# Entries of two expert stages and the retention stage: the order of statistics, weight splits and waits

**Profiler page.** How to read it: one execution, slowest core, us unless ns; L and a number is a source line. 1 busy time by engine, 2 the same in 40 slices (tenths; PEclk the granted TensorE clock), 3 DMA queues, 4 the chain that set the end, 5 groups by cost and what they waited for, 6 DMA issues and landing times. The chain is left out here.

```text
span 2816.9 us, 40780 instructions
## 1 busy us (share of the span) xinstructions
PE 2165.6 (77%) x15418; PEld 1334.0 (47%) x15418; DVE 1571.9 (56%) x2680; ACT 1327.2 (47%) x2252; POOL 332.4 (12%) x368
## 2 busy tenths in 40 slices
PE   2988788873788888871699933665349999999998
PEld 1655556652222321221588832444226666666665
DVE  3655455558878778715477745877453334333332
ACT  1554354542377717750466622544124545454443
POOL 3000000002000600003100032344400000000000
PEclk9999999996589969985799975766559999999999
DMA  4010101300000000001677731000020000000000
GB/s 117 1 37 1 37 1 36 120 20 3 0 1 1 1 0 1 1 2 47 201 237 237 233 111 44 1 1 1 1 61 31 1 31 30 31 25 6 31 1 31
DMA packets 117818, 125.02 MB, mean 44 GB/s; under 512 B 33353, under 2 KB 95247, under 8 KB 117519
## 3 DMA queue, kind: packets, MB, share of 16 engines
q1 hardware_dynamic: 105104, 103.83, 12.2%
q0 software_dynamic: 3840, 10.49, 1.3%
q10 hardware_dynamic: 8704, 8.39, 0.9%
HBM read 99.62 MB, written 23.07 MB: 44 GB/s over the span
## 5 line engine op out<-in xcount | busy, mean ns | idle before, releaser
L1506 ACT ACTIVATE moe_hf<-moe_pH,moe_b 128x512 f32<-128x512 f32 x256 | 174.2, 680 | 361.4 <-PE moe_pH L1638 361.3
L1001 DVE TENSOR_REDUCE attn_qa<-attn_pair 128x1 f16<-128x1024 f32 x256 | 303.9, 1223 | 67.6 <-PE attn_pair L1225 66.7
L904 ACT ACTIVATE attn_arena<-attn_spare 128x512 f32<-128x512 f32 x512 | 269.5, 605 | 95.0 <-PE attn_spare L1252 94.7
L1594 DVE TENSOR_TENSOR moe_hlo<-moe_hf,moe_hhi 128x512 f16<-128x512 f32 x256 | 177.0, 692 | 192.8 <-ACT moe_hhi L1515 191.5
L1653 PE MATMUL moe_pY<-moe_e_lo,moe_hhi 128*128 128x256 f16 x1024 | 279.1, 273 | 0.0
L1654 PE MATMUL moe_pY<-moe_e_hi,moe_hlo 128*128 128x256 f16 x1024 | 279.1, 273 | 0.0
L1651 PE MATMUL moe_pY<-moe_e_hi,moe_hhi 128*128 128x256 f16 x1024 | 279.1, 273 | 0.0
L1636 PE MATMUL moe_pH<-moe_xhi,moe_e_hi 128*128 128x512 f16 x512 | 196.9, 385 | 29.1 <-issue 9.8
L1225 PE MATMUL attn_pair<-attn_kT,attn_qT 64*128 64x512 f16 x512 | 185.8, 455 | 23.6 <-DVE attn_qa L1001 12.9
L1581 DVE SCALAR_TENSOR_TENSOR X<-moe_pY,moe_we,X 128x256 f32<-128x256 f32 x128 | 53.1, 477 | 260.5 <-PE moe_pY L1654 260.5
L1637 PE MATMUL moe_pH<-moe_xlo,moe_e_hi 128*128 128x512 f16 x512 | 196.3, 383 | 0.0
(11 more groups left out here) (391 smaller groups left out, 4919.3 us busy)
## 6 DMA issues: line engine op xcount, KB each, us to landing
moe_up_raw<-in_L_ffn_w_gate_proj SPq DMA_DIRECT2D x32, 512.0 KB, 5.1
moe_up_raw<-in_L_ffn_w_up_proj SPq DMA_DIRECT2D x32, 512.0 KB, 6.4
moe_dn_raw<-in_L_ffn_w_down_proj SPq DMA_DIRECT2D x32, 512.0 KB, 3.7
moe_e_raw<-in_L_ffn_W SPq DMA_DIRECT2D x16, 1024.0 KB
trunk_w_raw<-in_L_tok_w SPq DMA_DIRECT2D x10, 1024.0 KB
rows_x<-trunk_zeros SPq DMA_DIRECT2D x8, 1024.0 KB, 11.1
moe_xr<-rows_x SPq DMA_DIRECT2D x32, 256.0 KB, 6.5
rows_y<-moe_yo ACTq DMA_DIRECT2D x32, 256.0 KB, 6.0
```

The source lines that it names most:

```text
L904: act.activation(prob[:, n % NP, :], bank[4 + n % NS], ACT.Exp).then_inc(m["exp_done"], 1)
L1001: dve.tensor_reduce(qa[:, t, h, MX, 0:1], slot("max", i, u)[:], AX.XY, ALU.max, negate=True).then_inc(m["mx_done"], 1)
L1506: act.activation(hf[:, f % NH, :], pH[:, f % 2, :], ACT.Relu, scale=1.0 / WS, bias=b1[:, bass.ds(i * 2 + e, 1), f]).then_inc(m["hf_done"], 1)
L1594: dve.tensor_tensor(hlo[:, n, f, :], hf[:, f % NH, :], hhi[:, n, f, :], ALU.subtract).then_inc(m["hlo_done"], 1)
```

**Old kernel.**

| what (profile of the kernel before) | us |
|---|---|
| busy: TensorE, VectorE, ScalarE, GpSimd | 2165.6, 1571.9, 1327.2, 332.4 |
| routed entry: first instruction, logits read | 1262.94, 1295.90 |
| retention entry: first instruction, first product | 1701.67, 1741.40 |
| gated entry: first instruction, first product | 2041.05, 2094.58 |
| TensorE busy, granted clock in 1262.9 to 1315.0 | 11.15, 0.50 |
| the same in 1701.5 to 1746.0 | 15.21, 0.50 |
| the same in 2041.0 to 2097.5 | 13.47, 0.50 |
| one group: statistics, aggregates (VectorE) | 1.40, 0.38 |
| one group: variance, root (GpSimd) | 0.23, 1.04 |
| one group: normalizing (VectorE), transposes (TensorE) | 1.38, 1.97 |
| one group: high part (ScalarE), low part (VectorE) | 1.08, 1.28 |
| retention weights: 12 transposes, high, low part | 3.44, 1.91, 2.29 |
| bias of the gated experts, three steps (VectorE) | 2.44, 2.44, 2.28 |

**Computes.**

```python
def _layernorm(x):            # over the last axis, no scale or shift
    ...
# L0_ffn: softmax gate, the best 2 of 16 experts per token
probs = jax.nn.softmax(x @ w_gate, axis=-1)
topk_vals, topk_idx = jax.lax.top_k(probs, K)
routing_weights = topk_vals / jnp.sum(topk_vals, axis=-1, keepdims=True)
for e in range(E):
    we = jnp.sum(jnp.where(topk_idx == e, routing_weights, 0.0), axis=-1)
    out = out + we[:, None] * (((x @ w_up_proj[e]) * jax.nn.silu(x @ w_gate_proj[e])) @ w_down_proj[e])
# L1_attn: retention, 16 heads of 16
Q, K, V = (jnp.einsum('bsd,hud->bshu', x, W) for W in (WQ, WK, WV))
R = jnp.einsum('bhij,bjhd->bihd', jnp.einsum('bihd,bjhd->bhij', xpos(Q), xpos(K)) * D[None], V)
y = group_norm(R.reshape(b, s, d), gamma, beta, h) @ WO
# L1_ffn: 8 experts, each weighted by its sigmoid gate where that is over 0.5
probs = jax.nn.sigmoid(x_flat @ Wg + bg)
weights = probs * (probs > 0.5)
h = jax.nn.relu(jnp.einsum('td,edh->eth', x_flat, W1) + b1[:, None, :])
expert_out = jnp.einsum('eth,ehd->etd', h, W2) + b2[:, None, :]
combined = jnp.einsum('te,etd->td', weights, expert_out)
...
h = h + stage(_layernorm(h))   # for each of the three
```

**Patch.** In all three stages the statistics get buffers for all 16 tiles, and VectorE takes those of the four groups first, without awaiting constants. In the routed stage the transposed tokens get a second PSUM buffer (`turned_x`) and two buffers of high and low parts, and group g+1 is transposed ahead of the gate product of group g. In retention the weights' transposes, copies and splits move behind the tokens on each engine, and GpSimd's memsets of `qa`, `ka` and `qT` behind the roots. In the gated stage the first expert's weights are loaded ahead of the small operands and split after the tokens; on VectorE their low parts come between the logits and the gate's end. TensorE awaits gate and biases ahead of the first output product rather than ahead of the first up product.

```diff
# gated experts
+            load(0)
             with nc.allow_non_contiguous_dma(reason="small parameters"):
...
-            load(0)
             sp.wait_ge(m["wlo_done"], NG)
...
-            for q in range(NG):
-                split_hi((16 * NWD,), 0, q)
-            act.wait_ge(m["g_in"], 16)
-            act.activation(g_hi[:], g_raw[:], ACT.Copy, scale=WS).then_inc(m["g_split"], 1)
             for g in range(NG):
                 act.wait_ge(m["turned"], g + 1)
...
+                if g == 0:
+                    act.wait_ge(m["g_in"], 16)
+                    act.activation(g_hi[:], g_raw[:], ACT.Copy, scale=WS).then_inc(m["g_split"], 1)
+            for q in range(NG):
+                split_hi((16 * NWD,), 0, q)
...
-            dve.wait_ge(m["consts"], 4)
+            for g in range(NG):
+                layer_stats(dve, passed, X[:, four(g), :], stats[:, four(g)], mv[:, four(g)], m["st"], g).then_inc(m["mvd"], 1)
             for g in range(NG + 1):
                 if g < NG:
-                    layer_stats(dve, passed, X[:, g * GT:(g + 1) * GT, :], stats, mv, m["st"], g).then_inc(m["mvd"], 1)
                     dve.wait_ge(m["rs"], g + 1)
...
-            for q in range(NG):
-                split_lo(q + 1, 0, q)
...
             dve.tensor_tensor(logit[:], logit[:], bg[:].unsqueeze(1).to_broadcast([P, NT, E]), ALU.add).then_inc(m["pre_w"], 1)
+            for q in range(NG):
+                split_lo(q + 1, 0, q)
             dve.wait_ge(m["asteps"], 1)
...
-            pe.wait_ge(m["pre_w"], 1)
-            pe.wait_ge(m["bias_done"], 1)
-
             def body(i, last):
...
                     if k:
                         pe.wait_ge(m["y_added"], seen(i, k, 2))
+                    else:
+                        pe.wait_ge(m["pre_w"], 1)
+                        pe.wait_ge(m["bias_done"], 1)
# routed experts
+        turned_x = [pT[:], pH[0][:].rearrange("p n u t -> p n (u t)")]
...
+            for g in range(NG):
+                layer_stats(dve, passed[2], X[:, four(g), :], stats[:, four(g)], mv[:, four(g)], m["st"], g).then_inc(m["mvd"], 1)
             dve.wait_ge(m["g_split"], 1)
...
+            turn_x(0)
+            for g in range(NG):
+                if g + 1 < NG:
+                    turn_x(g + 1)
                 pe.wait_ge(m["xlo_done"], g + 1)
# retention
-            dve.wait_ge(w_ready, 1)
-            dve.scalar_tensor_tensor(out=wTlo[:], in0=wT[:], scalar=WS, in1=wThi[:], op0=ALU.mult, op1=ALU.subtract).then_inc(w_ready, 1)
-            dve.wait_ge(consts, 4)
-            dve.wait_ge(c_in, 16 * 9)
+            for g in range(NG):
+                layer_stats(dve, passed, X[:, four(g), :], stats[:, four(g)], mv[:, four(g)], m["stx"], g).then_inc(m["mvd"], 1)
...
+            dve.wait_ge(w_ready, 1)
+            dve.scalar_tensor_tensor(out=wTlo[:], in0=wT[:], scalar=WS, in1=wThi[:], op0=ALU.mult, op1=ALU.subtract).then_inc(w_ready, 1)
+            dve.wait_ge(consts, 4)
+            dve.wait_ge(c_in, 16 * 9)
```

More of the change, by code:

```diff
@@ L1392, in gated_experts @@
         bg = s.sb("bg", [P, E])
[L1393 to L1396, removed]
+        stats = s.sb("stats", [P, NT, 6])
+        mv = s.sb("mv", [P, NT, 2])
+        var = s.sb("var", [P, NT])
+        rstd = s.sb("rstd", [P, NT])
         mhalf = s.sb("mhalf", [P, GT])
@@ L1433, in loop, with four @@
             body(E // 2 - 1, True)
+        def four(g):
+            return slice(g * GT, (g + 1) * GT)
         @block.sync
@@ L1472, in _ @@
                 wait_apart(pool, passed, m["mvd"], g + 1)
-                pool.tensor_scalar(var[:], mv[:, :, 1], EPS, None, ALU.add).then_inc(m["va"], 1)
+                pool.tensor_scalar(var[:, four(g)], mv[:, four(g), 1], EPS, None, ALU.add).then_inc(m["va"], 1)
                 pool.wait_ge(m["va"], g + 1)
-                pool.tensor_tensor(rstd[:], var[:], mhalf[:], ALU.pow).then_inc(m["rs"], 1)
+                pool.tensor_tensor(rstd[:, four(g)], var[:, four(g)], mhalf[:], ALU.pow).then_inc(m["rs"], 1)
         @block.scalar
@@ L1535, in _ @@
                         dve.wait_ge(m["turned"], g - 1)
-                    norm_group(dve, X[:, g * GT:(g + 1) * GT, :], mv, rstd, xn[:, g % 2]).then_inc(m["xn_done"], 1)
+                    norm_group(dve, X[:, four(g), :], mv[:, four(g)], rstd[:, four(g)], xn[:, g % 2]).then_inc(m["xn_done"], 1)
                 if g:
@@ L1543, in _ @@
                     ins.then_inc(m["xlo_done"], 1)
-            for q in range(NG):
-                split_lo(q + 1, 0, q)
-            dve.wait_ge(m["g_split"], 1)
-            dve.scalar_tensor_tensor(out=g_lo[:], in0=g_raw[:], scalar=WS, in1=g_hi[:], op0=ALU.mult,
-                                     op1=ALU.subtract).then_inc(m["g_split"], 1)
+                if g == 2:
+                    dve.wait_ge(m["g_split"], 1)
+                    dve.scalar_tensor_tensor(out=g_lo[:], in0=g_raw[:], scalar=WS, in1=g_hi[:], op0=ALU.mult,
+                                             op1=ALU.subtract).then_inc(m["g_split"], 1)
+            dve.wait_ge(m["consts"], 4)
             count = [0]
@@ L1705, in routed_experts @@
         back = s.sb("back", [P, NT, D])
-        xhi = s.sb("xhi", [P, KD, GN], F16)
-        xlo = s.sb("xlo", [P, KD, GN], F16)
+        xhi = s.sb("xhi", [P, 2, KD, GN], F16)
+        xlo = s.sb("xlo", [P, 2, KD, GN], F16)
         logit = s.sb("logit", [P, NT, E])
@@ L1843, in _ @@
                 act.wait_ge(m["turned"], g + 1)
-                if g:
-                    act.wait_ge(m["logits"], g)
+                if g >= 2:
+                    act.wait_ge(m["logits"], g - 1)
                 for c in range(KD):
-                    ins = act.activation(xhi[:, c, :], pT[:, c, :], ACT.Copy)
+                    ins = act.activation(xhi[:, g % 2, c, :], turned_x[g % 2][:, c, :], ACT.Copy)
                 ins.then_inc(m["xhi_done"], 1)
@@ L1919, in _ @@
                 if g < NG:
-                    layer_stats(dve, passed[2], X[:, g * GT:(g + 1) * GT, :], stats, mv, m["st"], g).then_inc(m["mvd"], 1)
                     dve.wait_ge(m["rs"], g + 1)
-                    norm_group(dve, X[:, g * GT:(g + 1) * GT, :], mv, rstd, xn[:, g * GT:(g + 1) * GT]).then_inc(m["xn_done"], 1)
+                    norm_group(dve, X[:, four(g), :], mv[:, four(g)], rstd[:, four(g)], xn[:, four(g)]).then_inc(m["xn_done"], 1)
                 if g:
@@ L1926, in _ @@
                     for c in range(KD):
-                        ins = dve.tensor_tensor(xlo[:, c, :], pT[:, c, :], xhi[:, c, :], ALU.subtract)
+                        j = (g - 1) % 2
+                        if g >= 3:
+                            dve.wait_ge(m["logits"], g - 2)
+                        ins = dve.tensor_tensor(xlo[:, j, c, :], turned_x[j][:, c, :], xhi[:, j, c, :], ALU.subtract)
                     ins.then_inc(m["xlo_done"], 1)
@@ L2061, in _, with turn_x @@
             pe.wait_ge(m["g_split"], 2)
-            for g in range(NG):
+            def turn_x(g):
                 pe.wait_ge(m["xn_done"], g + 1)
-                if g:
-                    pe.wait_ge(m["xlo_done"], g)
+                if g >= 2:
+                    pe.wait_ge(m["xlo_done"], g - 1)
                 for c in range(KD):
                     for t in range(GT):
-                        ins = pe.transpose(pT[:, c, t * P:(t + 1) * P], xn[:, g * GT + t, c * P:(c + 1) * P], ident[:])
+                        ins = pe.transpose(turned_x[g % 2][:, c, t * P:(t + 1) * P], xn[:, g * GT + t, c * P:(c + 1) * P], ident[:])
                 ins.then_inc(m["turned"], 1)
+            turn_x(0)
+            for g in range(NG):
+                if g + 1 < NG:
+                    turn_x(g + 1)
                 pe.wait_ge(m["xlo_done"], g + 1)
@@ L2074, in _ @@
                     for c in range(KD):
-                        pe.matmul(out, xhi[:, c, tok], g_hi[:, c, :], start=(c == 0), stop=False)
-                        pe.matmul(out, xhi[:, c, tok], g_lo[:, c, :], start=False, stop=False)
-                        ins = pe.matmul(out, xlo[:, c, tok], g_hi[:, c, :], start=False, stop=(c == KD - 1))
+                        pe.matmul(out, xhi[:, g % 2, c, tok], g_hi[:, c, :], start=(c == 0), stop=False)
+                        pe.matmul(out, xhi[:, g % 2, c, tok], g_lo[:, c, :], start=False, stop=False)
+                        ins = pe.matmul(out, xlo[:, g % 2, c, tok], g_hi[:, c, :], start=False, stop=(c == KD - 1))
                 ins.then_inc(m["logits"], 1)
@@ L2256, in _ @@
             pool.memset(mhalf[:], -0.5).then_inc(consts, 1)
+            pool.wait_ge(consts, 1)
+            for g in range(NG):
+                wait_apart(pool, passed, m["mvd"], g + 1)
+                pool.tensor_scalar(var[:, four(g)], mv[:, four(g), 1], EPS, None, ALU.add).then_inc(m["va"], 1)
+                pool.wait_ge(m["va"], g + 1)
+                pool.tensor_tensor(rstd[:, four(g)], var[:, four(g)], mhalf[:, 0:GT], ALU.pow).then_inc(m["rs"], 1)
```

(28 more changed lines are left out.)

**Effect.** Change in run time: -1.3%.

The changed kernel takes 2783.53 us (median of four runs, 2782.72 to 2784.11) against 2819.94 us before in the same comparison: 36.4 us less in the median. The ratio of the means is 0.9865, 95% interval 0.9843 to 0.9887. The profiled execution took 2784.11 us, with a span of 2782.3 us.

What follows compares the result with a forecast made beforehand. The prediction took waits between engines in the three entries as the bound, with main loops starting only after them. Savings of 10 (routed), 12 (retention) and 18 (gated) make 40 us off 2821: 2781 us, range 2772 to 2792.

Steps and rivals of the forecast that it cites:

- The main cause: All three entries: chains of waits between engines, TensorE nearly idle at clock 0.50; shortening them takes 40 us off 2821.
- the routed entry: Routed stage's start: statistics first, then overlapping groups, bring the last low part 10 us earlier than the present 32 us.
- retention's first product: Retention entry: tokens end about 22 us in, then weights' copies and parts; first product at 28 us, not 39.7: 12 less.
- the gated stage's first low hidden part: Gated entry: it comes near 40 us after the stage's start, not 58.7: 18 us less.
- the routed statistics: Routed entry: statistics of all groups take about 7.4 us, four times 1.40, 0.38 and a short gap.
- its last low part: Routed entry: the last low part comes about 22 us after the start, 10 us less than before.
- the low parts of the weights: Gated entry: after the change they come near 30 us after the start.
- the biases: Gated entry: after the change they come near 38 us after the start.
- the high parts waited for weights that came late behind small transfers: Gated entry before the change: high parts wait 19.21 us for the weights, holding ScalarE's token splits.
- the second expert's load: Gated entry: issued at 30 us after the start and about 8 us long, it then holds ScalarE.
- The way to the other side: Idler entries and shifted loops leave retention and first expert at half clock some 45 us more: 2826 us; slower given 0.01.

Runs made afterwards that it cites:

- the new orders alone: The changed kernel with each group's statistics taken in turn again in all three entries; loads, weight splits, second buffers and late waits as changed; 2804.21 us.

**Why the prediction was right, and which of its terms were off.**

**The main cause, as forecast.** The three entries were chains of waits between engines, and the change shortened them: in the routed entry the logits were read 9.9 us earlier (10 forecast), retention's first product came 9.9 earlier (12), the gated stage's first low hidden part 19.1 (18), together 38.9 of the 40 us forecast. The time was to be 2781 us, and it is 2783.53. The steps on the way came out as well, so the sum does not rest on luck: the routed statistics took 7.6 us (7.4 forecast), its last low part ended after 22.1 (22), and in the gated stage the low parts of the weights ended after 29.6 and the biases after 37.0 (30 and 38).

What the forecast did not say is which of the two kinds of move earns what. With the statistics of all groups first and nothing else, the kernel took 2799.17 us (21.5 us less than before), with the new orders alone 2804.21 us (16.5 less). That these nearly add up to the whole is a chance sum over three stages. In the routed stage the two need each other (1.85 and 2.84 us alone, 9.92 together): with the new orders alone the chain of statistics and roots kept a group's period at 6.35 us, with statistics first alone the single transposed buffer kept it at 5.1, and only without both does VectorE run on. In the gated stage they add up but for 2.3 us (13.46 and 7.94 alone, 19.08 together). In retention statistics first alone gave 10.76 us, the orders 3.4 and both 9.92.

**Retention, a gain put too large by 2 us.** The first product was put 28 us after the stage's start; it came after 29.8. The step that was off: the sum holds no cost for GpSimd's memsets, which the change moves behind the roots. One normalizing instruction, 0.41 us in the others, took 3.67 us beside a 3.65 us memset. With the memsets back at the front all took 0.41 us at most, the first product came after 27.8 us, where the forecast had it, and the stage took 326.05 us instead of 330.14. The other step, moving the weights behind the tokens, earned little: statistics first alone brought the product to 29.0 us and the stage to 326.09. So retention would have been some 4 us shorter with statistics first and nothing else.

**Gated, the size right and one reason not borne out.** The prediction said that the high parts waited for weights that came late behind small transfers, and the change loads them ahead of these. With the load behind the small transfers again the kernel took 2782.73 us and the first low hidden part stayed at 39.6 us, so the early load earned nothing. What is left is the order of the engines' lists: before, the weight split stood ahead of the tokens' high parts in ScalarE's list and held them until the weights had arrived, about 15 us after the stage's start (the split began after 15.3 us). Once it stands behind them, ScalarE comes to it 20.1 us after the start and waits for nothing. The place of the split was not moved back alone.

**Late waits, rightly held small.** That the second expert's load would hold ScalarE was forecast, and it did, for 4.72 us. With TensorE waiting for the biases before the first product again the kernel took 2784.54 us and the stage 0.80 us more, both hardly more than repeats of the same code differ by.

**From 38.9 to 36.4.** The gated stage shortened by 15.85 us although its first low hidden part came 19.1 earlier. About 1.4 us go in the rest of the first eight hidden parts: TensorE stood 4.38 us behind ScalarE, and soon after its 512-column matmuls took 0.63 instead of 0.38 us, at a granted clock of 0.50. The last of the eight came 67.8 us after the start before the change and 50.2 after it, 17.6 us less. The remaining 1.8 us lie in the expert loop behind it, which nothing changed; its length from there to the end was between 708.1 and 709.9 us in the seven profiled executions, so no cause is shown for them. On the other side the routed stage shortened by 1.3 us more than its logits came earlier, and the part ahead of the first entry, which is the same code, took between 1260.2 and 1271.8 us in these executions. Beyond the 1.4 us, then, the 2.5 us between the entries' 38.9 and the kernel's 36.4 are not put down to a cause.

**The way to the other side** was that idler entries would leave retention and the first expert at half clock for some 45 us more. It did not come: the granted clock of the retention stage was 0.65 before and 0.69 after, of the gated stage 0.95 and 0.96.

**What to carry to other kernels.**

An entry of in-order engines is priced by its period for a group: write down which single-buffered value each step of the period waits for, and free all of them at once, since freeing one alone may give little (here 1.85 or 2.84 us instead of 9.92). Look up when an engine comes to a split before moving the load of its data: here that load's place made no difference. And an instruction moved off the critical path still has neighbours in time: here a memset moved out of the way of the roots fell on the normalizing. Last, judge each stage of a change that touches several: the total here was right while one stage would have been 4 us better with half of its moves.

**What the runs showed of the hardware.**

A GpSimd memset can hold a VectorE instruction for its whole length: one normalizing instruction of 128 by 256 fp32 took 3673 ns, against 406 in the median, beside a 3652 ns memset. It came back in every profiled execution with the memsets behind the roots: 3673 ns in three kernels, and 4499 ns with the new orders alone, where one instruction ran beside three memsets in a row. In the three kernels with the memsets ahead of the normalizing none took more than 414 ns. In the changed kernel the held instruction began at 1702.65 and the memset at 1702.53, so the memset was first. The statistics were not held: four of them took 1.37 us beside a 3.51 us memset. The Trainium skill, page "SBUF — State Buffer", section "SBUF: two separate sides", says that GpSimd and VectorE's two-port modes share one pair of ports as an exclusive lock, and that the loser blocks for the whole instruction. This case's trace agrees with that in the time, with 3.67 us beside 3.65; in which mode the instruction ran, no run here shows.

TensorE's clock fell after a short stand. After 4.38 us idle the first matmuls still took 0.39 and 0.38 us at a granted clock of 1.00 (2.4 GHz); from the fourth on they took 0.63 us at 0.50 (1.2 GHz), in a stretch in which the engine was busy throughout (columns as in the view of the stages):

```profile
2062.50:2063.10 0.60, 0.60 (x3) 0.31 (x4) 0.60 (x2) 0.60 (x2) 0.00 (x0) 1.00 0.00 0
2063.10:2066.50 3.40, 3.40 (x10) 1.22 (x8) 2.13 (x4) 2.53 (x5) 0.00 (x0) 0.50 0.00 0
```
